# Running key-value states of a head pair: one VectorE scan over chunks laid innermost, for a ScalarE copy and two additions

**Profile.** One profiled execution on the slowest core, in us unless ns is written; L12 is line 12 of the kernel. 1 busy time (PEld: TensorE's weight loads), 2 busy tenths in 40 slices (PEclk: granted clock), 3 DMA queues, 4 the chain that ended last, 5 costly groups with the idle time before them and its releaser, 6 DMA issues.

```text
span 537.7 us, 19243 instructions
## 1 busy us (share of the span) xinstructions
PE 502.8 (94%) x8294; PEld 419.4 (78%) x8294; DVE 408.0 (76%) x1105; ACT 327.9 (61%) x655; POOL 158.4 (29%) x177
## 2 busy tenths in 40 slices
PE   5899789989999899999999999998999989999986
PEld 4677667877888778887888778887888868787776
DVE  5689777786688876887778876879778885678654
ACT  4568556667556576566756675566756657556442
POOL 5105230342233440423305322233303242033322
PEclk9899999999999999999999999999999999999999
DMA  7000000000000000000000000000000000000101
GB/s 224 17 15 10 2 2 23 2 2 3 2 22 2 9 15 16 9 2 23 1 21 3 3 22 1 22 2 4 22 1 2 3 18 6 3 3 1 23 1 39
DMA packets 11906, 8.10 MB, mean 15 GB/s; under 512 B 1456, under 2 KB 11312, under 8 KB 11824
## 3 DMA queue, kind: packets, MB, share of 16 engines
q1 hardware_dynamic: 10992, 6.49, 4.5%
q10 hardware_dynamic: 832, 0.39, 0.3%
HBM read 4.79 MB, written 2.10 MB: 13 GB/s over the span
## 4 chain that ended last, share of the span: by engine, by line
PE 65%; DVE 24%; ACT 5%; issue 5%; POOL 1%; DMA 0%; DVEq 0%
DVE probs L1176 7%; PE sc L659 6%; PE pr_k L514 5%; PE pr_q L514 5%; PE avs L677 5%; PE mx L497 4%; PE ks L616 4%; PE sc L514 4%; PE pr_k L623 3%; PE avs L696 3%; PE avs L514 3%; PE mx L466 2%; PE mx L468 2%; PE mx L467 2%; PE ks L640 2%
## 5 line engine op out<-in xcount | busy, mean ns | idle before, releaser
L371 POOL TENSOR_TENSOR oT_lo<-oT,oT_hi 128x512 fp32r<-128x512 f32 x63 | 84.8, 1346 | 163.3 <-ACT oT L1003 163.3
L1176 DVE TENSOR_TENSOR probs<-sc,causal 128x512 f32<-128x512 f32 x128 | 82.3, 685 | 23.5 <-PE sc L659 23.1
L1160 DVE SCALAR_TENSOR_TENSOR kT<-e_k,r_k 128x512 f32<-128x512 f32 x64 | 44.2, 690 | 27.4 <-ACT r_k L971 27.4
L1160 DVE SCALAR_TENSOR_TENSOR qT<-e_q,r_q 128x512 f32<-128x512 f32 x64 | 44.5, 695 | 23.9 <-ACT r_q L978 23.0
L977 ACT ACTIVATE e_q<-pr_q 128x512 f32<-128x512 f32 x64 | 38.4, 599 | 34.6 <-PE pr_q L514 34.6
L659 PE MATMUL sc<-qT,kT 64*64 64x128 f32 (+1 forms) x2048 | 54.9, 245 | 0.0
L989 ACT ACTIVATE k_rows<-pr_k 128x384 f32<-128x384 f32 x64 | 31.5, 492 | 38.4 <-PE pr_k L623 38.4
L659 PEld LDWEIGHTS sc<-qT,kT 64*64 64x64 f32 x2048 | 49.0, 134 | 1.7 <-issue 1.7
L970 ACT ACTIVATE e_k<-pr_k 128x512 f32<-128x512 f32 x64 | 38.7, 604 | 14.7 <-PE pr_k L514 14.6
L1189 DVE TENSOR_TENSOR o_rows<-avs,rden 128x512 f32<-128x512 f32 x64 | 44.3, 692 | 2.2
L623 PE MATMUL pr_k<-turns_and_swap,kT 128*128 128x128 f32 x192 | 33.9, 285 | 12.3 <-DVE kT L1160 12.3
(11 more groups left out here) (240 smaller groups left out, 1225.9 us busy)
## 6 DMA issues: line engine op xcount, KB each, us to landing
x_in<-in_L_attn_x SPq DMA_DIRECT2D x15, 64.0 KB, 2.4
x_in<-in_L_attn_x SPq DMA_DIRECT2D x7, 128.0 KB, 2.1
out<-x SPq DMA_DIRECT2D x7, 128.0 KB, 2.3
out<-x SPq DMA_DIRECT2D x14, 64.0 KB, 2.4
w_raw<-in_L_attn_Wv SPq DMA_DIRECT2D x1, 512.0 KB, 4.3
w_raw<-in_L_attn_Wk SPq DMA_DIRECT2D x1, 512.0 KB, 5.1
w_raw<-in_L_attn_Wq SPq DMA_DIRECT2D x1, 512.0 KB, 5.9
wo_raw<-in_L_attn_Wo SPq DMA_DIRECT2D x1, 512.0 KB, 6.7
```

Source lines behind the costliest of these rows:

```text
L371: pool.tensor_tensor(oT_lo[:, p, :], oT[:, p % 2, :], oT_hi[:, p, :].bitcast(F32), ALU.subtract) \
L1160: dve.scalar_tensor_tensor(to[:, p % 3, :], e[:], 1.0, r[:], ALU.min, ALU.add).then_inc(phi_set, 1)
L1176: dve.tensor_tensor(probs[:, p % 2, e, :, :].rearrange("p (n m) t -> p n m t", n=2), sc[e][:].rearrange("p (n m t) -> p n m t", n=2, t=P), ...
```

**Timings so far.**

| | before |
|---|---|
| median of 3 runs | 537.96 us (537.84 to 539.24) |
| profiled execution's own time | 539.49 us |
| its span | 537.7 us |
| TensorE (PE) matmul busy | 502.8 us, 94% |
| VectorE (DVE) busy | 408.0 us, 76% |
| ScalarE (ACT) busy | 327.9 us, 61% |
| GpSimd (POOL) busy | 158.4 us, 29% |
| chain that ended last | PE 65%, DVE 24%, ACT 5%, issue 5% |

**Computes.**

```python
x = x + 0.5 * ffn(layernorm(x), sign_weight)
h = layernorm(layernorm(x)) * ln1_g + ln1_b      # the attention block gets layernorm(x) as its x
Q, K = elu(h @ Wq) + 1, elu(h @ Wk) + 1          # 16 heads x 64
V = h @ Wv
S, z = cumsum(K outer V, over t), cumsum(K, over t)
out = (Q . S) / max(Q . z, 1e-6)
...                                              # @ Wo, residual, MLP, residual, residual
x = x + 0.5 * ffn(layernorm(x), sign_weight)
```

**Patch.** The states and the products are laid out with the chunk index innermost (three neighbouring floats are one entry of the three chunks), and one scan on VectorE, `state = mask * state + product` along the columns, forms all three states. The mask `same_column` is 0 at chunk 0 and 1 elsewhere, so that the sum starts anew at each entry; GpSimd sets it once. TensorE now writes the products and reads the states at every third float.

```diff
-        state = sb("state", [P, 2, NC - 1, AUG])
+        state = sb("state", [P, 2, AUG, NC - 1])
+        same_column = sb("same_column", [P, AUG, NC - 1])
-        kv = ks[:, 0:(NC - 1) * AUG].rearrange("p (c n) -> p c n", c=NC - 1)
+        kv = ks[:, 0:AUG * (NC - 1)].rearrange("p (n c) -> p n c", c=NC - 1)
...
+            pool.memset(same_column[:], 1.0).then_inc(fills, 1)
+            pool.wait_ge(fills, 4)
+            pool.memset(same_column[:, :, 0:1], 0.0).then_inc(columns_set, 1)
...
-                        last = pe.matmul(kv[r, c, 0:HEAD + 1], k_rows[:, c, r], v_aug[:, c, p, e, 0:HEAD + 1],
+                        last = pe.matmul(kv[r, 0:HEAD + 1, c], k_rows[:, c, r], v_aug[:, c, p, e, 0:HEAD + 1],
...
-                            pe.matmul(av_rows[to, e, c, 0:HEAD + 1], qT[r, p % 3, t], state[r, p % 2, c - 1, 0:HEAD + 1],
+                            pe.matmul(av_rows[to, e, c, 0:HEAD + 1], qT[r, p % 3, t], state[r, p % 2, 0:HEAD + 1, c - 1],
...
-            def first_state(b, p):
-                act.wait_ge(kv_filled, b * NP + (p + 1))
-                act.activation(state[:, p % 2, 0, 0:HEAD + 1], kv[:, 0, 0:HEAD + 1], ACT.Copy).then_inc(state0_set, 1)
...
             def states(b, p):
                 dve.wait_ge(kv_filled, b * NP + (p + 1))
-                for c in range(1, NC - 1):
-                    if c == 1:
-                        dve.wait_ge(state0_set, b * NP + (p + 1))
-                    else:
-                        dve.wait_ge(state_set, (b * NP + p) * (NC - 2) + (c - 1))
-                    dve.tensor_tensor(state[:, p % 2, c, 0:HEAD + 1], state[:, p % 2, c - 1, 0:HEAD + 1],
-                                      kv[:, c, 0:HEAD + 1], ALU.add).then_inc(state_set, 1)
+                dve.tensor_tensor_scan(state[:, p % 2, 0:HEAD + 1, :].rearrange("p n c -> p (n c)"),
+                                       same_column[:, 0:HEAD + 1, :].rearrange("p n c -> p (n c)"),
+                                       kv[:, 0:HEAD + 1, :].rearrange("p n c -> p (n c)"),
+                                       0.0, ALU.mult, ALU.add).then_inc(state_set, 1)
...
+            dve.wait_ge(columns_set, 1)
```

More of the change, by code:

```diff
@@ L202, in macaron_kernel @@
         ones_set = sem("ones_set")
+        columns_set = sem("columns_set")
         swap_set = sem("swap_set")
@@ L231, in macaron_kernel @@
         kv_filled = sem("kv_filled")
-        state0_set = sem("state0_set")
         state_set = sem("state_set")
@@ L608, in turn_out @@
                 elif p == NP - 2:
-                    pe.wait_ge(state_set, (b * NP + NP) * (NC - 2))
+                    pe.wait_ge(state_set, (b * NP + NP))
                 elif p == NP - 1:
@@ L612, in turn_out @@
                 else:
-                    pe.wait_ge(state_set, (b * NP + p + 3) * (NC - 2))
+                    pe.wait_ge(state_set, (b * NP + p + 3))
                 pe.wait_ge(out_rows_set, b * NP + (p + 1))
@@ L633, in keys_values @@
                 if b * NP + p > 0:
-                    pe.wait_ge(state_set, (b * NP + p) * (NC - 2))
+                    pe.wait_ge(state_set, (b * NP + p))
                 if p >= 3 or (b > 0 and p == 0):
@@ L663, in earlier_chunks @@
             def earlier_chunks(b, p):
-                pe.wait_ge(state_set, (b * NP + (p + 1)) * (NC - 2))
+                pe.wait_ge(state_set, (b * NP + (p + 1)))
                 if p == 0:
@@ L1038, in iteration @@
                     exp_k(b, 1)
-                first_state(b, 0)
                 for p in range(NP):
@@ L1064, in iteration @@
                         act.activation(wf1_hi[:], wf1_raw, ACT.Copy).then_inc(wf1_hi_set, 1)
-                    if p + 1 < NP:
-                        first_state(b, p + 1)
             act.dma_start(X0_PARTS[0][1], X0_PARTS[0][0]).then_inc(x0_loaded, 16)
```

**Forecast.** The prediction took TensorE to set the pace, with VectorE close behind. The slower scan passing on 0.09 us at 24 waits, 2.2 us less overlap, added about 1.8 us, giving 539.8 us, range 536.3 to 545.0.

**After the run.** The kernel now needs 2.3% more time.

The changed kernel takes 550.52 us (median of 4 runs, 550.03 to 551.38) against 538.03 us before (4 runs): a ratio of 1.0229, 95% interval 1.0215 to 1.0243, or 12.5 us more. The profiled execution took 550.68 us, and its span is 549.0 us.

What follows compares the result with a forecast made beforehand.

Steps and rivals of the forecast that it cites:

- The direction: Whole kernel: slower was given 0.50, within 0.3% of before 0.33, faster 0.17.
- ScalarE's copy: ScalarE: removing the 64 copies, 14.5 us of work after 48.3 us idle, was worth next to nothing.
- the scan at 0.56 us: VectorE: a scan over 195 columns takes 0.56 us against 0.47 for two additions, 0.09 us more per pair.
- The rival, a scan at full rate: VectorE: the scan keeps full rate and saves 0.11 us at 24 waits, ending at 535.3 us; faster overall 0.17.
- 24 of TensorE's waits: TensorE: 11 waits for states and 13 for kT each pass on 0.09 us, about 1.8 us after overlap.
- the one on the strided layouts: Strided layouts could cost more; only the key-value products' PSUM writes got a size, 6 us, at chance 0.15.
- a risk of 6 us: TensorE: key-value products written at every third column stretch by 0.1 us for each of 64 pairs; chance 0.15.

**Why the prediction was wrong.**

The prediction was 539.8 us, range 536.3 to 545.0, and the kernel took 550.52 us, 12.5 us more than before. The direction came out right, but mostly by luck: 10.8 us of the loss come from reads whose price the forecast put at nothing. The main cause is that TensorE reads the states, the moving operand of its matmuls, at every third float in SBUF (12 bytes apart). The matmuls that read them hold 48.4 us for 37.2. With the change whole but these reads put back on neighbouring floats (other values, the same work) the kernel took 539.75 us, and with nothing changed but the layout of the states it took 549.96 us (the kernel before took 538.3 us in the same runs).

- The prediction said that ScalarE's copy was worth next to nothing, since ScalarE had idled 48.3 us in front of it. The trace fits this: ScalarE is busy 12.9 us less, and its idle time before its operation on `k_rows` rose from 38.4 to 96.1 us. No run took the copy out alone.
- It put the scan at 0.56 us, two column times (2 x 1.05 ns) a result, against 0.47 us for the additions. The scan took 0.55 us. The Trainium skill ("DVE: opcode table, instruction layouts, handler registers and perf-mode slots", section 6) has it at half throughput, and the trace agrees: at full rate the same rows give 0.36 us. The rival, a scan at full rate that ends at 535.3 us, falls with that.
- It let 24 of TensorE's waits, 11 for states and 13 for kT (the keys, from the same VectorE queue), pass on 0.09 us of the scan's delay each, about 1.8 us in all. The change without its strided reads cost 1.45 us (ratio 1.0022, interval 1.0008 to 1.0035). That is near the term, but not by the way that was forecast: in the profile of that run the 9 waits for states at the transposes grew from 1.8 to 2.6 us, 0.09 us each, while the 13 for kT were 12.4 us against 12.3. What the rest of the 1.45 us is stays open, as the run holds the strided products and the copy's removal too.
- The step that failed is the one on the strided layouts. It named both layouts together, but priced only the key-value products, "now written at every third column", as a risk of 6 us with a chance of 0.15, and left it out of the sum. The products in PSUM did not grow (34.6 us before, 34.4 after). The Trainium skill ("SBUF — State Buffer", the note on cachelines) says that any non-contiguous PSUM access slows matmuls significantly; these writes at 12 bytes do not show it. The reads of the states, the other half of the layout, were priced at nothing. They cost 0.17 us a pair, on the engine that sets the pace: 10.9 us over 64 pairs.

That a longer read would show was in reach before the run; its size was not. A pair reads its three states in 12 products, recorded as 24 matmuls of 65 columns, and had 0.40 us for them. If the four quarters of the array that the kernel addresses work side by side, that leaves an estimated 1 ns a column (24 x 65 / 4 = 390 columns), on an engine that was busy for 94% of the span. There was little room to hide a slower read. The size came from the runs. With the kernel before and its states spread to every second float the time was 539.09 us, and with every fourth float 558.49 us. The Trainium skill ("SBUF — State Buffer", the note on cachelines) says that SBUF has lines of 16 bytes, that at least two accesses have to fall in each for full bandwidth, and that fp32 is free up to a stride of 4. The runs agree with its two accesses a line: 8 bytes cost next to nothing, 12 and 16 bytes do cost. They differ from its stride of 4: that is the 16 bytes that took 558.49 us, and the measurement decides.

**What to carry to other kernels.**

A new layout has two sides: for every operand that it touches, list who writes it and who reads it, and price each reader on the engine that sets the pace first. Here the layout that suited one VectorE scan was read by 12 products a pair on TensorE, and 0.17 us a pair there outweighed all else that the change brought (1.45 us). Spreading the states to every second float cost 0.8 us, which the noise does not tell from nothing; every third cost 2.1% and every fourth 3.7% of this kernel.

**What the runs showed of the hardware.**

- A moving operand in SBUF whose fp32 neighbours lie more than 8 bytes apart slowed TensorE here. A pair's state block took 0.398 us with neighbouring floats, 0.412 at 8 bytes, 0.565 at 12 and 0.725 at 16. Over the 390 columns of the estimate above, the last two are 1.45 and 1.86 ns a column, a ratio of 1.28. These fit a price of about 1.9 ns for each stretch of 16 bytes that the read touches (0.75 and 1 a column, a ratio of 1.33): 8 bytes, at half a stretch a column, would want 0.95 ns, just under the 1.02 ns that a column takes with neighbouring floats. This price is an estimate from four blocks, and the mechanism is not shown. A cost that grows with the gap past 8 bytes fits them as well; strides above 16 bytes, where the two would part, were not run, nor was a matmul of another shape.
- VectorE and ScalarE slowed as well in the kernels that kept the copy and the additions. An addition of 65 columns took 218 ns before, 219 at 8 bytes, 240 at 12 and 268 at 16; ScalarE's copy took 227, 233, 261 and 291 ns. Little of it reached TensorE, whose waits for the states at the transposes were 1.8, 1.8, 1.9 and 2.2 us.
- The matmul writes into PSUM at 12 bytes between neighbours showed no price (mean 225 ns, both before and after).
